# One loop for all six pseudo-inverse iterations, and dummy matmuls in five TensorE pauses

**Profile.** The page is one execution under the profiler, slowest core; times in us unless marked ns, Lnnn a source line. Parts: engine busy times, 40 slices in busy tenths (PEclk is TensorE's granted clock), DMA queues, the critical chain, the costliest instruction groups (busy, mean ns, idle before and its releaser), DMA issues. The chain is left out here.

```text
span 198.1 us, 6326 instructions; the slowest of 8 cores (188.5 to 198.1 us)
## 1 busy us (share of the span) xinstructions
PE 178.9 (90%) x2700; PEld 155.4 (78%) x2700; DVE 96.3 (49%) x339; ACT 73.5 (37%) x201; POOL 48.6 (25%) x97
## 2 busy tenths in 40 slices
PE   7576999999998999998699997999969899999992
PEld 6355898789795786797699887967867799999991
DVE  0044274947949478565455634580452343333321
ACT  2000764382364672122043324424155424344321
POOL 8043151421522215043346507000320000000000
PEclk9999999999999999969799999556985999999999
DMA  4999999991000000000000069843000000000000
GB/s 97 243 272 337 265 244 335 303 313 47 0 2 0 3 0 7 0 7 3 0 0 3 0 188 273 255 111 129 3 3 2 0 3 2 3 0 3 3 0 23
DMA packets 8029, 17.25 MB, mean 87 GB/s; under 512 B 1724, under 2 KB 4296, under 8 KB 8008
## 3 DMA queue, kind: packets, MB, share of 16 engines
q1 hardware_dynamic: 7892, 16.90, 29.6%
q10 hardware_dynamic: 116, 0.06, 0.1%
HBM read 16.84 MB, written 0.11 MB: 86 GB/s over the span
## 5 line engine op out<-in xcount | busy, mean ns | idle before, releaser
L975 ACT ACTIVATE ht_sb<-ps,b1t_sb 128x148 f32<-128x148 f32 x48 | 15.7, 381 | 21.8 <-PE ps L797 18.8
L797 PE MATMUL ps<-xm_sb,w1t_sb 64*128 64x148 f32 x288 | 23.4, 317 | 0.5 <-ACT ht_sb L975 0.5
L1216 DVE TENSOR_TENSOR ht_sb<-ht_sb,cb_sb 128x148 f32<-128x148 f32 x48 | 13.3, 311 | 20.0 <-ACT ht_sb L975 19.7
L797 PEld LDWEIGHTS ps<-xm_sb,w1t_sb 64*128 64x128 f32 x288 | 21.1, 207 | 2.2 <-issue 1.4
L813 PE MATMUL ps<-ht_sb,w2t_sb 128*64 128x148 f32 x288 | 19.9, 291 | 0.0
L1281 POOL TENSOR_TENSOR v_sb<-x_sb,cst_sb 128x228 f32<-128x228 f32 x24 | 14.5, 628 | 19.5 <-PE ps L648 19.5
L515 PE MATMUL ps<-wtok_sb,pt_oth_sb 128*126 128x192 f32 x96 | 17.1, 328 | 1.9 <-DMA pt_oth_sb<-pat_oth 1.6
L813 PEld LDWEIGHTS ps<-ht_sb,w2t_sb 128*64 128x64 f32 x288 | 17.9, 137 | 0.9 <-issue 0.9
L1247 POOL TENSOR_TENSOR ex_sb<-ex_sb,rz_sb 114x304 f32<-114x304 f32 (+1 forms) x18 | 11.5, 640 | 26.6 <-DVE rz_sb L1039 26.6
L515 PEld LDWEIGHTS ps<-wtok_sb,pt_oth_sb 128*126 128x126 f32 x96 | 15.6, 188 | 2.5 <-DMA pt_oth_sb<-pat_oth 2.4
L648 PE MATMUL ps<-x_sb 64*38 64x38 f32 x576 | 14.7, 208 | 2.3 <-issue 1.6
(11 more groups left out here) (161 smaller groups left out, 285.9 us busy)
## 6 DMA issues: line engine op xcount, KB each, us to landing
w1t_sb<-w SPq DMA_DIRECT2D x8, 576.0 KB, 10.2
w2t_sb<-w SPq DMA_DIRECT2D x8, 576.0 KB, 5.7
pt_oth_sb<-pat_oth SPq DMA_DIRECT2D x8, 378.0 KB, 10.1
wqk_sb<-wqk SPq DMA_DIRECT2D x4, 192.0 KB, 8.2
wtok_sb<-w_tok SPq DMA_DIRECT2D x3, 192.0 KB, 3.7
pickt_sb<-pick SPq DMA_DIRECT2D x1, 512.0 KB
wv_sb<-wv SPq DMA_DIRECT2D x4, 72.0 KB
wproj_sb<-wproj SPq DMA_DIRECT2D x1, 288.0 KB
```

Of the source, the lines that this page charges most:

```text
L797: last = mm(h_bank[hidden_bank(j + i)][:, 0:MC], w1t[rows, e, f // 2, c, :], xm[rows, c, :], start=(c == 0), stop=(c == KC - 1))
L975: nc.scalar.activation(ht[:, j % RING, :], h_bank[hidden_bank(j)][:, 0:MC], ACT.Gelu, bias=b1t[:, e, f:f + 1])\
L1216: VE.tensor_tensor(ht[:, j % RING, :], ht[:, j % RING, :], cb[:, j // FC, :], ALU.mult).then_inc(hc_done, 1)
```

**Starting point.**

- time, median of 3 runs: 200.52 us (198.46 to 201.14)
- the profiled execution: 199.9 us, span of its slowest core (core 4) 198.1 us
- span of the cores: 188.5 to 198.1 us
- busy on core 4: PE 178.9 us (90%), DVE 96.3 (49%), ACT 73.5 (37%), POOL 48.6 (25%)
- mean granted TensorE clock: 1.000 on core 6, 0.931 on core 4, 0.938 to 0.974 on the others

**Computes.**

```python
h = tokens(x)                                   # 32 images, 37 tokens, 192 features
# Nystrom attention, 12 heads, 64 landmarks
a = softmax(q_landmarks @ k_landmarks.T)        # attn1 = attn2 = attn3 here: one token per landmark
z = a.T / (max(col sums) * max(row sums))       # maxima over all images and heads
for _ in range(6):
    xz = a @ z
    z = 0.25 * z @ (13 * I - xz @ (15 * I - xz @ (7 * I - xz)))
h = h + (attn1 @ (z @ (attn3 @ v))) @ w_proj.T + b_proj
# transformer layer
h = h + attention(layernorm(h)) @ out_proj.T + b
xm = layernorm(h)
probs = softmax(xm @ router_w.T + router_b)     # 8 experts, top 2, renormalised
h = h + sum(combine[:, e] * (gelu(xm @ w1[e] + b1[e]) @ w2[e] + b2[e]) for e in range(8))
```

**Change tried.** All six iterations of the inverse run in one loop on TensorE: in each pass first the squares of the four images, then their four multiplies. All four `own_u` are issued ahead of it; for this the product that spreads the maxima writes into the upper half of bank 4 instead of bank 6. The loop's `hint_back_edge=False` is left to its default. The other engines take the steps of the two pairs in the matching order. Five more groups of dummy matmuls are issued: 8 behind `T0` in the first stage (`W8`), 5, 4 and 3 ahead of the steps 3, 9 and 12 of pair 1, and 6 ahead of the hidden units 4 and 5 of the experts. Those for steps above 9 write to the bank of the experts' output.

```diff
-FILL = {(0, 3): 11, (0, 9): 8}
+FILL = {(0, 3): 11, (1, 3): 5, (0, 9): 8, (1, 9): 4, (1, 12): 3}
+GELU_FILL = 6
...
-        spread_max = bank[6]
+        spread_max = bank[4][:, 256:512]
...
-        PE_ORDER = ("E0 E1 E2 T0 E3 T1 Q0 T2 E4 ...
+        PE_ORDER = ("E0 E1 E2 T0 W8 E3 T1 Q0 T2 E4 ...
...
-        LAG = 1
-        SEQUENCE = []
-        for k in range(2 * ITERS + LAG):
-            SEQUENCE += [("I", t, k - t * LAG) for t in range(OT) if 0 <= k - t * LAG < 2 * ITERS]
+        SEQUENCE = [("I", t, k) for k in range(2 * ITERS) for t in range(OT)]
...
-            run(PE_ORDER, {"E": embed, "T": turn, ...
+            run(PE_ORDER, {"W": lambda n: keep_busy(cs_bank, n), "E": embed, "T": turn, ...
...
-            for i in range(2):
+            for i in range(OWN):
                 own_u(i)
...
                     if j == 0:
                         pe.wait_ge(w1_in, 16 * E)
+                    if j == 4:
+                        keep_busy(y_bank, GELU_FILL)
...
-            both(square, 0)
-            own_u(2)
-            both(multiply, 0)
-            both(square, 1)
-            own_u(3)
-            with nc.Fori(1, ITERS, 1, engines=[pe.engine], hint_back_edge=False):
-                both(square, 0)
-                both(multiply, 1)
-                both(multiply, 0)
-                both(square, 1)
-            both(multiply, 1)
+            with nc.Fori(0, ITERS, 1, engines=[pe.engine]):
+                for s in range(OWN):
+                    square(s)
+                for s in range(OWN):
+                    multiply(s)
...
-                keep_busy(bank[3], FILL.get((t, k), 0))
+                keep_busy(y_bank if k > 9 else bank[3], FILL.get((t, k), 0))
                 chain(t, k)
```

More of the change, by code:

```diff
@@ L373, in unit_view @@
             return b[0:R, 0:n * w].rearrange("p (a n) -> p a n", n=w)
-        PE_ORDER = ("E0 E1 E2 T0 E3 T1 Q0 T2 E4 T3 S0 Q1 E5 M0 M1 S1 T4 E6 S2 T5 M2 M3 Q2 E7 M4 M5 S3 T6 E8 S4 T7 M6 M7 "
+        PE_ORDER = ("E0 E1 E2 T0 W8 E3 T1 Q0 T2 E4 T3 S0 Q1 E5 M0 M1 S1 T4 E6 S2 T5 M2 M3 Q2 E7 M4 M5 S3 T6 E8 S4 T7 M6 M7 "
                     "Q3 E9 S5 T8 M8 M9 S6 T9 M10 M11 Q4 A0 M12 A1 M13 S7 A2 A3 V0 S8 V1 G0 G1 M14 M15 M16 M17 G2 G3").split()
@@ L624, in own_u @@
                 last.then_inc(u_ps, 1)
-            run(PE_ORDER, {"E": embed, "T": turn, "Q": qk, "S": scores, "M": sums, "A": own_at, "G": own_gram, "V": own_v})
+            run(PE_ORDER, {"W": lambda n: keep_busy(cs_bank, n), "E": embed, "T": turn, "Q": qk, "S": scores, "M": sums, "A": own_at, "G": own_gram, "V": own_v})
             pe.wait_ge(at_sb, OWN)
@@ L816, in down @@
                                 last.then_inc(down_done, 1)
-            def both(step, t):
-                for s in images_of(t):
-                    step(s)
-            both(square, 0)
-            own_u(2)
-            both(multiply, 0)
-            both(square, 1)
-            own_u(3)
-            with nc.Fori(1, ITERS, 1, engines=[pe.engine], hint_back_edge=False):
-                both(square, 0)
-                both(multiply, 1)
-                both(multiply, 0)
-                both(square, 1)
-            both(multiply, 1)
+            with nc.Fori(0, ITERS, 1, engines=[pe.engine]):
[3 more added lines that the diff above has]
+                    multiply(s)
             def busy_chain(t, k):
-                keep_busy(bank[3], FILL.get((t, k), 0))
+                keep_busy(y_bank if k > 9 else bank[3], FILL.get((t, k), 0))
                 chain(t, k)
```

**Outcome.** Change in run time: -4.4%.

| | before | after |
|---|---|---|
| time, median | 200.3 us (198.5 to 201.1, 4 runs) | 191.4 us (190.7 to 191.9, 4 runs) |
| ratio | | 0.956, 95% interval 0.949 to 0.964 |
| span of the cores in the profiled execution | 188.5 to 198.1 us | 186.8 to 189.7 us |
| mean granted clock | 0.931 to 1.000 | 0.982 to 1.000 |

Medians are over all executions of a kernel; ratios leave out those in which one die's cores took over 1% longer than the other's at a lower clock, or that took over 1.5% longer than the fastest of the same kernel.

What follows compares the result with a forecast made beforehand. TensorE was taken to bound the kernel, through product issue and granted clock. From 200.5 us, less 2 for the inverse and 3.5 for the clock, plus 0.3 for excess dummies, came 195.3 us, range 189.5 to 199.5.

Steps and rivals of the forecast that it cites:

- the two places of the gain: TensorE's inverse, taken to save 2 us, and the granted clock in the attention and router stages behind it, 3.5 us.
- the clock term: Stages behind the inverse: dummies in marginal pauses keep several cores' clock, winning 3.5 of the 9.6 us between two cores.
- The four, three and six at later pauses act likewise: Later pauses behind the inverse: these dummies shorten them like the five ahead of the second pair's features; no separate size.
- The six may exceed their pause by 0.3 us: Ahead of the fifth hidden unit: six dummies may outlast the pause they fill, costing 0.3 us.
- The inverse: Of 4.5 us idle ends and slow first-pass issue, 2 us go as separate start and end code disappears.
- The wait of 0.38 us ahead of the first square: Start of the inverse: this 0.38 us goes, now filled by value products; part of the 2 us.
- the order in the steady part is the same, so nothing is won per pass: Steady loop passes of the inverse: still four squares, then four multiplies, so no gain per pass.
- the new loop also has a first pass of the same size, so the idle remains: First loop pass of the inverse: idle from code passed for the first time, 1.59 us mid-pass before, remains.
- The strongest way to the other side: Lowered clock returns elsewhere on at least one core, first loop pass stalls longer, dummies delay real work: about 201.5 us.

**Why the prediction was right, and which of its steps were off.**

**Main cause.** The granted clock. Before, six of eight cores fell to 0.50 (1.2 GHz) in the second attention behind a pause of 1.05 us ahead of the second image pair's features, and the stage (from the query and key products of the first pair to the first hidden unit) took up to 25.2 us instead of the 19.5 of a core at full clock. Five dummy matmuls in that pause stop it. With them, in five kernels profiled on 8 cores each, no core lost more than 0.3 us there; without them, in three kernels, 14 of 24 cores did. Taking these five alone out of the changed kernel brought 194.9 us instead of 191.4 (ratios to the kernel before 0.985 and 0.956). On the slowest core this stage gave 5.7 of the 8.4 us between 198.1 and 189.7.

**The result** lies inside the forecast range, 3.9 us below the 195.3 us forecast; the way and the two places of the gain were right, and most of the distance is the clock term.

**What bounds the kernel** was said rightly: TensorE, by the rate at which products are issued and by its clock. Filling the pauses cost a core at full clock nothing: every stage behind the inverse has the same length to 0.1 us with and without dummies.

**The clock term** was right in kind and short in size. The prediction took 3.5 of the 9.6 us between the core at 0.931 and the core at 1.000, on the ground that the pauses were marginal and several cores would be saved. All eight were saved in the second attention, and the gap between the slowest and a full-clock core shrank from 9.6 to 2.7 us, so 6.9 us came back. The prediction put five dummies at 0.6 us, more than half of the pause of 1.05 us. It reckoned from 22 matmuls in 2.6 us, but 22 matmuls are eleven dummies, and five are ten matmuls, so about 1.2 us: 1.20 us was measured, and the pause is closed and not halved. Whether a core falls differs from core to core with the same instructions, and the slowest of eight had met the bad case: in 14 further executions of the kernel before, its mean clock was never above 0.965. Closing the pause helped the maximum more than the mean: the slowest core gained 8.4 us, the mean of the eight 5.9 us. Part of the clock's gain lies in the inverse, where five of eight cores lost clock before and three of eight after; the slowest core gained 1.9 us in that stage. The Trainium skill, TensorE: Matmul & The Clock Gate, section "HAM oscillation — how this bites in real kernels", tells of TensorE falling back to the lower level behind waits for transfers, with restructuring for denser work as the cure. The traces agree in kind, though the wait here was for VectorE and shorter than those of the example: the granted clock is 0.50 behind the 1.05 us pause on 14 of 24 cores, and 1.00 with it filled.

**"The four, three and six at later pauses act likewise"** (dummy matmuls) was not borne out. Without all thirteen the kernel took 191.3 us, and four of eight cores lost about 1.5 us in the first hidden units with or without them. Over all kernels profiled it was 9 of 40 cores with them and 10 of 24 without, so a small effect is not ruled out.

**"The six may exceed their pause by 0.3 us"** was wrong: the stage from the first hidden unit to the spread of the expert weights takes 6.2 us at full clock with and without them.

**The inverse** was put at 2 us, and that size was about right, with luck, as two things behind it were not foreseen. Between the one core that kept full clock all through before and one such core after, value products and inverse went from 29.6 to 28.3 us, 1.3 us; over the cores that kept it in this stage they went from 29.6 to 30.5 us (three cores) to 27.8 to 28.3 us (five), 1.8 us between the medians. The wait of 0.38 us ahead of the first square went, as forecast. The two things:

First, "the order in the steady part is the same, so nothing is won per pass" overlooked a loss: a pass went from 3.77 to 3.91 us. The order is the same, but the loop's edge has moved. The period is a ring: first square, eight VectorE operations, last multiply, first square. Before, on core 6 (timeline, last VectorE operation and next square):

```profile
104.51 0.38 DVE L1107 SCALAR_TENSOR_TENSOR v_sb<-ps,v_sb 128x228 f32<-128x228 f32 x1
105.48 0.20 PE L648 MATMUL ps<-x_sb 64*38 64x38 f32 x1
```

After, on core 5:

```profile
97.62 0.39 DVE L1098 SCALAR_TENSOR_TENSOR v_sb<-ps,v_sb 128x228 f32<-128x228 f32 x1
...
98.74 0.63 PE L647 MATMUL ps<-x_sb 64*38 64x38 f32 x25
```

From start to start that link took 0.97 us before and 1.12 after. With the changed loop turned so that its edge stands between two squares, off the ring, and with the same loop hint, a pass took 3.77 us again.

Second, "the new loop also has a first pass of the same size, so the idle remains" was right for the kernel as changed, but for a reason that the prediction did not see: where the stops fall. They come at fixed places along TensorE's instructions. In the changed kernel the first is after 65 squares and the second after 95 of 96 multiplies; 31 squares and 95 multiplies lie between, 126 products with as many weight loads, so 252 instructions and some waits. With the eight dummies (16 matmuls) of the first stage taken out, the first stop came 16 matmuls later, after 81 squares. The Trainium skill, Runtime: NRT & Kernel Launch, section "Instruction fetch mechanics", says that the sequencer refills its instruction memory in blocks of 256 instructions and that a taken branch outside what it holds stalls on a fetch. The spacing of 252 and some waits agrees with that, which makes refills the likely cause of the stops; no run here shows the refill itself. That crossing a block is mostly hidden, as the same section has it, does not hold for these stops of 0.26 to 1.8 us, among products that go out every 0.02 us. The eight dummies put into the first stage pushed the loop 16 matmuls along, so that the second stop fell on its last product, with a third wait of 0.30 us at the first edge. With these eight alone taken out, value products and inverse took 26.4 to 26.6 us on all eight cores and the kernel 188.6 us instead of 191.4, the fastest that was run (ratios to the kernel before 0.948 and 0.956, with intervals that overlap). The stops seem to cost clock too: in the two kernels with the new loop and without these eight no core of 16 fell to 0.50 in the inverse, and in the six others 15 of 48 did.

**So the parts do not add.** The dummies alone on the old loop gave 190.7 us, the loop alone 192.2, both together 191.4. In value products and inverse, on the quickest cores at full clock, the new loop is worth 28.5 - 27.8 = 0.7 us with the first-stage dummies in place, and 29.6 - 26.4 = 3.2 us without them. The forecast sum was 2 for the inverse and 3.5 for the clock, less 0.3, so 5.2 us. Measured in the profiled executions are 1.5 us between two full-clock cores and 6.9 us in the gap to the slowest, so 8.4 us (8.9 in the medians of the times): 3.4 us of the clock term were missing.

**The strongest way to the other side** was that the lowered clock returns elsewhere while the first loop pass stalls longer and the dummies delay real work. It showed in small: four of eight cores lose about 1.5 us in the first hidden units, one more than before; and the dummies of the first stage did delay work, through the second stop of the first pass, by 1.4 to 1.9 us in the inverse at full clock.

**What to carry to other kernels.**

With several cores the time is that of the unluckiest: compare the stages of a full-clock core with those of the slowest, find the pause ahead of the first slow stretch, and fill that one; then measure which other fillers earn their place. Any instructions put ahead of a loop move it against the places where the instruction stream stops, so a group of dummies can cost up to 2 us some 70 us later: read the first pass in the trace after each such edit. Keep the loop's edge off the chain of engines that sets its period.

**What the hardware showed that was not expected.**

- A stop in TensorE's instruction stream every 126 matmuls with their weight loads, 0.26 to 1.8 us each, when the inverse's small matmuls are passed for the first time; the later passes of the loop show none. The same stop moved by exactly 16 matmuls when 16 were taken out some 70 us ahead of it.
- The loop's back edge cost 0.14 us a pass where it lay on the ring of dependencies, and nothing that the pass time shows where it did not (3.91 against 3.77 us).
- Behind a pause of about 1.05 us TensorE was granted 0.50 of its clock (1.2 GHz) for 10.2 to 13.6 us on six of eight cores before the change, though it showed as busy 4.00 of 4.00 us, and they lost 4.2 to 5.8 us; on two of eight cores the same code kept its clock.
